# Both halves of the up projection ahead of turning h, in a quantised FFN on eight cores

### What does this kernel compute?

```python
def fp4_quant_dequant(x):                 # blocks of 16 along the last dim
    scale = jnp.maximum(jnp.max(jnp.abs(xb), axis=-1, keepdims=True) / 6.0, 1e-12)
    idx = jnp.searchsorted(_MID, jnp.abs(xb / scale))
    return _GRID[idx] * jnp.sign(xn) * scale
def ffn(x):                               # w_gate, w_up: 704 x 256, w_down: 256 x 704
    h = silu(fp4_linear(x, w_gate)) * fp4_linear(x, w_up)
    return fp4_linear(h, w_down)          # fp4_linear quantises both operands
x = x + gla(layernorm(x)); x = x + ffn(layernorm(x))
x = x + attention(layernorm(x)); x = x + ffn(layernorm(x))
```

### What does the change do?

In `slot` of PE's program, the call for the second half of the up projection, with the semaphore increment, stands directly behind the first half, ahead of the turning of h and x, and no longer behind them. The instructions are the same in number and kind.

```diff
                     if t + 1 >= 1:
                         pe.wait_ge(done["h"], t + 1)
                     project(up_ps, wuT, 1 - p, 0)
+                    project(up_ps, wuT, 1 - p, 1).then_inc(done["up"], 1)
                 project_turn_rows(t, 0)
                 if there(t - 1):
                     pe.wait_ge(done["hq"], t)
@@
                 project_turn_rows(t, 1)
                 if proj and there(t - MATMUL_LAG):
                     project_turn_x(t - MATMUL_LAG)
-                if there(t + 1):
-                    project(up_ps, wuT, 1 - p, 1).then_inc(done["up"], 1)
                 project_turn_rows(t, 2)
                 if proj and there(t - MATMUL_LAG):
                     project_qk(t - MATMUL_LAG)
```

### What does the profiler show before the change?

One profiled execution on the slowest core, in us unless ns is written; L12 is line 12 of the kernel. 1 busy time (PEld: TensorE's weight loads), 2 busy tenths in 40 slices (PEclk: granted clock), 3 DMA queues, 4 the chain that ended last, 5 costly groups with the idle time before them and its releaser, 6 DMA issues.

```text
span 582.3 us, 8986 instructions; the slowest of 8 cores (577.1 to 582.3 us)
## 1 busy us (share of the span) xinstructions
PE 485.3 (83%) x2994; PEld 317.8 (55%) x2994; DVE 415.1 (71%) x988; ACT 258.5 (44%) x591; POOL 264.3 (45%) x397
## 2 busy tenths in 40 slices
PE   4676788878885888997898789999999987799976
PEld 3566678876763455564465445444443325465654
DVE  1897887879575889867257778897778423879761
ACT  3634446565343211236658245566577772121210
POOL 3688978888642657757642000000000123656530
PEclk9877789878897989999899789999999998989987
DMA  7900000000003000000000000000000000000000
GB/s 219 292 9 2 0 2 1 2 1 1 1 1 73 1 1 1 0 1 0 1 0 2 1 2 2 2 2 1 1 2 2 2 2 0 0 11 9 19 18 18
DMA packets 8126, 10.27 MB, mean 18 GB/s; under 512 B 969, under 2 KB 7634, under 8 KB 8018
## 3 DMA queue, kind: packets, MB, share of 16 engines
q1 hardware_dynamic: 8082, 9.71, 6.1%
HBM read 8.60 MB, written 1.05 MB: 17 GB/s over the span
## 4 chain that ended last, share of the span: by engine, by line
PE 56%; DVE 24%; issue 8%; POOL 7%; ACT 4%; DMA 0%; ACTq 0%; DVEq 0%; POOLq 0%
PE att_OT_ps L2232 6%; PE ffn_shared_ps L700 6%; PE att_MX L2182 5%; PE att_ST L2215 5%; DVE att_maxes L2045 4%; PE gla_z_ps L1648 4%; PE ffn_up_ps L594 4%; PE ffn_gate_ps L594 3%; PE ffn_hT_ps L672 2%; PE gla_score_ps L1590 2%; PE gla_bank L1682 2%; PE ffn_gate_ps L612 2%; POOL att_QT L1285 2%; DVE ffn_hq L147 2%; DVE front_xn L199 2%
## 5 line engine op out<-in xcount | busy, mean ns | idle before, releaser
L2045 DVE TENSOR_REDUCE att_maxes<-att_MX 128x1 f32<-128x512 f32 (+3 forms) x192 | 93.8, 550 | 20.9 <-PE att_MX L2185 14.4
L2160 ACT ACTIVATE att_PT<-att_ST 128x512 f32<-128x512 f32 (+3 forms) x192 | 83.3, 491 | 38.5 <-PE att_ST L2218 27.3
L2182 PE MATMUL att_MX<-att_KT,att_QT 128*128 128x512 bf16 (+3 forms) x192 | 61.4, 340 | 5.5 <-DVE att_maxes L2045 3.4
L2215 PE MATMUL att_ST<-att_QT,att_KT 128*128 128x512 bf16 (+3 forms) x192 | 61.3, 332 | 2.7 <-ACT att_PT L2160 2.3
L2122 POOL TENSOR_TENSOR x_all<-x_all,att_w_bo 128x256 f32<-128x256 f32 x8 | 5.8, 725 | 122.8 <-DVE x_all L2080 122.7
L700 PE MATMUL ffn_shared_ps<-wdT,ffn_hqT 128*128 128x256 f32 x192 | 52.4, 418 | 1.9 <-ACT ffn_hqT L554 1.9
L700 PEld LDWEIGHTS ffn_shared_ps<-wdT,ffn_hqT 128*128 128x128 f32 x192 | 36.9, 205 | 17.2 <-issue 7.5
L135 POOL TENSOR_TENSOR ffn_h<-ffn_h,ffn_hmagic 128x704 f32<-128x704 f32 x16 | 26.8, 1673 | 42.4 <-DVE ffn_hmagic L128 42.4
L594 PE MATMUL ffn_up_ps<-wuT,ffn_xqT 128*128 128x352 f32 x128 | 45.3, 478 | 0.0
L594 PE MATMUL ffn_gate_ps<-wgT,ffn_xqT 128*128 128x352 f32 x128 | 41.7, 469 | 1.1 <-ACT ffn_xqT L560 1.1
L545 ACT ACTIVATE ffn_silu<-ffn_gate_ps 128x704 f32<-128x704 f32 x16 | 12.1, 757 | 68.2 <-PE ffn_gate_ps L594 61.0
(11 more groups left out here) (244 smaller groups left out, 1235.2 us busy)
## 6 DMA issues: line engine op xcount, KB each, us to landing
att_KT<-const_fills SPq DMA_DIRECT2D x1, 1024.0 KB, 11.0
att_QT<-const_fills SPq DMA_DIRECT2D x1, 1024.0 KB, 7.0
out<-x_all SPq DMA_DIRECT2D x8, 128.0 KB, 1.7
x_all<-x SPq DMA_DIRECT2D x1, 768.0 KB, 11.2
att_QT<-L_ffn_w_down SPq DMA_DIRECT2D x1, 704.0 KB, 12.0
att_QT<-L_ffn_w_gate SPq DMA_DIRECT2D x1, 640.0 KB, 7.3
att_QT<-L_ffn_w_up SPq DMA_DIRECT2D x1, 640.0 KB, 8.6
gla_mask<-const_level_masks SPq DMA_DIRECT2D x1, 448.0 KB, 12.2
```

Source lines behind the costliest of these rows:

```text
L2045: VE.tensor_reduce(maxes[:, ph, hh, i % HALF_TILES, half:half + 1], MX[:, u % UNIT_RING, 0:unit_keys(i, half)[0]], AX.X, ALU.max).then_inc ...
L2160: A(PT[:, m % 2, hh, cs:QHALF], ST[:, (GROUP * m + hh) % SCORE_RING, cs:QHALF], ACT.Exp, scale=SCALE_B).then_inc(done["exp"], 1)
L2182: last = mm(MX[:, u % UNIT_RING, 0:keys], QT[:, PHASES[ph][0], h, at:at + P], KT[:, h, k_first:k_first + keys], start=True, stop=not masked)
L2215: last = mm(ST[:, n % SCORE_RING, cs:QHALF], KT[:, h, kt * P:(kt + 1) * P], QT[:, qh, h, cs:QHALF], start=True, stop=not diag)
```

### What were the times without the change?

| what | us |
|---|---|
| median of 3 timed runs | 583.15 |
| lowest of them | 582.13 |
| the profiled execution, its own time | 584.11 |
| its span, core 3, the slowest | 582.3 |
| spans of the 8 cores | 577.1 to 582.3 |
| PE busy | 485.3 (83%) |
| DVE busy | 415.1 (71%) |
| ACT busy | 258.5 (44%) |
| POOL busy | 264.3 (45%) |

### What was expected?

VectorE was taken to carry the longest chain of waits. Longer PE slots, 16.9 us, against 19.3 us of idle time gave -2.4; two estimates on top, +2.4 and +1.2, made together +1.2: 584.4 us, range 580.0 to 588.5.

### Did it help?

The kernel now needs 1.3% more time.

| | before | after |
|---|---|---|
| median of the timed runs, us | 585.1 (4 runs) | 591.34 (4 runs) |
| lowest, us | 582.13 | 591.06 |
| the profiled execution: time, and span of the slowest core | 584.11, 582.3 (core 3) | 591.06, 589.2 (core 0) |
| spans of the 8 cores | 577.1 to 582.3 | 581.5 to 589.2 |

The ratio is 1.0126, with a 95% interval of 1.009 to 1.0163: about 7.3 us slower (0.0126 of 582 us).

The account below looks back on a forecast made before the run.

Parts of the forecast that it names:

- VectorE's 19.3 us of idle time ahead of h: VectorE waits for up to be whole before starting the next tile's h; 19.3 us over 15 tiles that can go.
- the copy time stays when the half is gone from it: From turning h to down's first weights, ScalarE's copy sets the release; about 2.1 us stay without the half in between.
- a slot of PE without pauses grows by 1.21 us: A PE slot that waits for nothing goes from 8.85 to about 10.06 us, the half being paid again in front.
- the 16.9 us of longer slots: PE's slots in the FFN stages, 1.21 us longer each, cost 16.9 us over 14 slots.
- -2.4: Net over the FFN slots: 16.9 us of longer PE slots against 19.3 us of VectorE idle time saved.
- the last down starts later and the addition of it delays the last h: End of each FFN stage: down starts about 1.2 us later, VectorE's addition precedes the last quantised h; +2.4 for two stages.
- the Q/K product loses its cover: In slots with attention projections, ScalarE's copy ahead of the Q/K product is no longer covered; at least one half, +1.2 us.
- a hope that it would fall less: VectorE's idle time could go most where PE had waited long for quantised h and its clock fell; no separate size.
- The forecast of the other side: PE's idle time ahead of turning h absorbs the moved half, VectorE sets the pace, half of 19.3 us goes: 574 us.

### Why was the prediction wrong?

The kernel was forecast at 584.4 us, about the same, with a range up to 588.5. It took 591.34, and 1.26% more than the kernel before. The main cause of the outcome is the lost cover. From the first turning of h to the down product about 2.1 us pass, whatever PE does in between, since ScalarE has to copy what was turned; half an up projection (1.2 us) used to fill most of what PE's own turning leaves of that, and now each later slot holds an idle hole of about 1.05 us ahead of the down product or, with attention projections, ahead of the Q/K product. From the fourth to the eighth h of the second stage the old order took 36.5 to 36.8 us on all cores and the new 39.5, with the clock high or low elsewhere; from the fifth to the eighth of the first stage it was 33.9 and 37.6 us, at a granted clock of 1.00 in both. With the new order in slots 4 and later alone the kernel was 1.0121 times the time before, with it in the earlier slots alone 1.0022 (0.9991 to 1.0054), and with the whole change 1.0126. TensorE's lower clock in the second stage makes the loss bigger: with products that nobody reads in PE's pauses of that stage, which kept its down products at 3.02 us or less, the new order was at 1.006 and the old at 0.9971, 0.9% apart.

- That VectorE's 19.3 us of idle time ahead of h could go: half right. On one core it fell from 22.1 to 12.6 us. But the idle time ahead of the next instruction that needs PE, the addition of the down product, rose from 14.3 to 30.3 us. VectorE was made to wait for another product of the same engine. Of the 9.5 us by which the first fell, 7.7 lie ahead of the first five h of the first stage and the first four of the second.
- That the copy time stays when the half is gone from it, and a slot of PE without pauses grows by 1.21 us: right. The length was forecast at 10.06 us, from 8.85, and measured at 9.87, from 8.69: 1.18 more. Both sums are too long by 0.16 us, since they take the gate products at their 2.63 us, and the next product starts 2.47 us after them. "The MATMULs themselves stay in program order", as the Trainium skill has it (TensorE: Matmul & The Clock Gate, "Step-by-step: what each phase is for"). The trace agrees: in the changed first stage ScalarE has copied the turned h at 252.88 us, before the turned x that Q/K needs, and still the down product starts only behind the Q/K product (at 255.70 us, Q/K at 253.47 after its 1.05 us of idle time).
- That the 19.3 us and the 16.9 us of longer slots can be set against each other, for -2.4: this is the step that failed. They lie in different slots, and neither was there in full. The early slots, where VectorE was behind, saved 1.9 us up to the fifth h of the first stage (37.0 to 35.2 us on most cores), and 1.8 us up to the fourth of the second when PE's pauses there were filled with unread products (25.7 to 23.9); unfilled, the lower clock of the first down product took these 1.8 back (25.9 or 26.1 us before, 26.1 after). Early slots of the second stage also got a new hole, 0.47 us ahead of a gate product, where the half of up had covered ScalarE's copy of the turned x. The late slots, where PE had little or no pause to give up, added 3.7 and 2.8 us. So the slots came to +2.8 us and not to -2.4, 3.7 us saved of the 19.3 and 6.5 added of the 16.9. A saving ahead of late slots is swallowed by PE's own cycle: with the new order confined to the early slots the kernel gained nothing that can be measured, with it confined to the late ones it lost 1.21%, about 7 us.
- That the last down starts later and the addition of it delays the last h, 1.2 us a stage: about right, a little small. At the full clock the second stage's tail (from the start of the last h to the end of the last down product) takes 17.74 us in the new order and 15.90 in the old (a core of the kernel with only its early slots changed), 1.8 more. In the first stage the eighth h to the last addition went from 34.9 to 36.9 us on most cores, with the granted clock at 0.95 and then 0.91.
- That the Q/K product loses its cover, +1.2 us on top: the mechanism was right, the place in the sum wrong. PE waits 1.05, 1.05 and 1.00 us there in three slots, but then it does not wait ahead of the down product, and a slot grew once, from 12.44 to 13.63 us. The longer slots already hold it. Changing the first stage alone cost 0.77% (0.49 to 1.05%), about 4.5 us.
- The clock was left out of the sum but for a hope that it would fall less: the second step that failed. It fell more. The first down product of the second stage took 5.3 to 5.6 us on all cores, where it had taken 2.95 to 3.7. The last two took 5.0 and mostly 5.8 us on six of the eight cores, and 3.05 on two. What PE did before: idle 1.95 and 0.88 us ahead of the first, 0.95 and 2.12, then 0.95 and 1.32 us ahead of the last two and their turnings. With unread products in these pauses all took 2.95 to 2.98 us. Then the stage lasted 88.3 us in the new order, and 85.6 in the old on the cores that came in at full clock. So of the 5.3 to 6.8 us that the second stage grew by (from 89.4 on three cores or 87.9 on five to 94.7 on six), about 2.7 are the wait and the other 2.6 to 4.1 are the clock. On the two cores whose last down products kept the full clock the stage took 89.4 us.

That the clock at rest is the lower one and activity raises it is also what the Trainium skill says (TensorE: Matmul & The Clock Gate, "What's actually happening": "the default state is throttled, and activity releases the throttle"). By that page the fillers should restore the clock, and they did, with the down products at 2.95 to 2.98 us.

The forecast of the other side, that PE's pauses ahead of turning h take the moved half in nearly all slots and the kernel comes to 574 us, did not come. On one core PE had 7.8 us of such pauses in the second stage before, but in five places: three in the early and middle slots, and two (2.12 and 1.31 us) behind the last up projection, where there is no half left to move. The last two slots with an up projection had none.

What stays open is the clock's part in the first stage, which was not run with fillers. Its middle part is wait alone. Core 0 from the fifth to the eighth h; the columns are the stretch, its length, busy us and records of PE, its weight loads, VectorE, ScalarE and GpSimd, the granted clock, then the DMA. Before:

```profile
227.90:261.80 33.90, 33.74 (x133) 20.89 (x132) 26.76 (x53) 9.61 (x21) 22.04 (x22) 1.00 0.00 0
```

The same after the change:

```profile
228.30:265.90 37.60, 34.38 (x136) 21.68 (x134) 26.62 (x53) 9.88 (x21) 21.98 (x22) 1.00 0.00 0
```

What follows the eighth h is not divided. From the first h to the end of PE's attention projections it is 135.3 us before and 138.2 after on most cores, and from there to the start of the second FFN stage 160.8 and 160.5. The changed first stage also reaches into the second: with the new order in the first stage alone, the second took 89.3 to 89.5 us on all eight cores, where before the change five of them took 87.9. Why two cores with the same pauses are granted different clocks is open too.

### What carries over to other kernels?

Work that stands between a producer and the engine that copies its result out is cover, even if it has nothing to do with either. Before moving it, look up in the trace what the next instruction of the in-order engine waits for, and count that wait as bare. Set gains and costs against each other slot by slot, not as sums over a stage: idle time on one engine can only be won in the slots where the other one has time to give.

### What did the runs show of the hardware?

- The pauses between the last products of the changed kernel were alike to 0.01 us on two cores of one execution (0.95, 2.12, 0.95, 1.32, 0.95 us), and still the granted clock was 0.97 over the end of the one and 0.70 over that of the other: 17.7 against 23.1 us from the last h on. A metric that takes the slowest of eight cores sees the worst of them: with the new order in the second stage alone that stage took 94.7 us on two cores of eight and 89.4 on the others, and the kernel was 0.91% slower.
- The granted clock fell without a long pause: in the changed kernel the first down product of the second stage ran at 5.3 to 5.6 us, and not at 3.0, on all eight cores, after pauses of 1.95 and 0.88 us with 1.4 us of turning between them.
- Unread products in PE's pauses made the kernel before faster, 0.9971 of its time (0.9958 to 0.9984), although they add instructions to its busiest engine.
